# Expert-choice layers that run every expert on every token, with zero gates, in place of gathered token lists

## What was changed

`choose_tokens` and `expert_mlps` go, and `dense_experts` does the work of both in one stage. Each expert runs on all 4096 tokens, in 8 units of 512, so that a layer has 64 units. The gate of a token that an expert did not choose is zero, and VectorE multiplies by the gate and adds to x in SBUF, 128 tokens at a time. The norm stage keeps the transposed tokens in SBUF and loads the weights of all 8 experts; nothing is stored to DRAM but the final output. The steps of the search are put between the units, one in each of the first 19; since the gates are not known yet, ScalarE keeps the outputs of the first 24 units in SBUF, and VectorE adds them in with the units after those. In each unit one bias product of 512 columns stands where four of 128 columns stood. The search's arithmetic is kept, up to the mask; the ranking that numbered the chosen tokens is gone with the lists.

```diff
-def choose_tokens(nc, C, name, logits, cap, slot_id, slot_gate):
+def dense_experts(nc, C, name, x, xT_all, logits, cap, w1, b1col, w2, bias_at, out=None):
+    nch = nt // 4
+    NC = 4
+    UNITS = E * nch
+    KEPT = 3 * nch
...
+        h = st.sb("hidden", [P, 2, NC, SEQ])
+        y_kept = st.sb("y_kept", [P, KEPT, SEQ])
...
+        gates = st.sb("gates", [P, nt, E])
...
+        adds_after, total = {}, 0
+        for n in range(KEPT, UNITS):
+            total += 4
+            adds_after[n] = total
+            if n - KEPT < KEPT:
+                total += 4
+                adds_after[n - KEPT] = total
+
+        def wait_y_bank(pe, n):
+
+            if n < 2:
+                return
+            if n - 2 < KEPT:
+                pe.wait_ge(s_kept, n - 1)
+            else:
+                pe.wait_ge(s_acc, adds_after[n - 2])
...
+            @block.tensor
+            def _(pe):
+                def first(n):
+                    e, c = divmod(n, nch)
+                    for j in range(NC):
+                        if n:
+                            pe.wait_ge(s_gelu, (n - 1) * NC + j + 1)
+                        pe.matmul(ps[:, j, :], w1[:, e, j * P:(j + 1) * P], xT_all[:, c * SEQ:(c + 1) * SEQ],
+                                  start=True, stop=True).then_inc(s_h, 1)
+
+                def second(n):
+                    e = n // nch
+                    pe.wait_ge(s_gelu, n * NC + NC)
+                    wait_y_bank(pe, n)
+                    bank = ps[:, 4 + n % 2, :]
+                    pe.matmul(bank, C["ones_bf"][0:3, :],
+                              spread(C["bias_rows"][:, bias_at + e * D:bias_at + (e + 1) * D], 4, 1),
+                              start=True, stop=False, skip_group_check=True)
+                    for k in range(4):
+                        for j in range(NC):
+                            mm = pe.matmul(bank[:, k * P:(k + 1) * P], h[:, n % 2, j, k * P:(k + 1) * P],
+                                           w2[:, e, j, :], start=False, stop=False, skip_group_check=True)
+                    mm.then_inc(s_y, 1)
...
+                def search(k):
+                    if k == 0:
...
+                    elif k <= DIGITS:
+                        pe.wait_ge(s_cnt, 3 * k)
+                        pe.matmul(p_sum, C["one_expert"][:, :], cnt[:, :], start=True, stop=True).then_inc(s_sum, 1)
...
+                for n in range(UNITS):
+                    first(n)
+                    if n >= 1:
+                        search(n - 1)
+                        second(n - 1)
+                second(UNITS - 1)
...
+                for n in range(UNITS):
+                    e = n // nch
+                    if n >= 2:
+                        act.wait_ge(s_y, n - 1)
+                    for j in range(NC):
+                        act.wait_ge(s_h, n * NC + j + 1)
+                        act.activation(h[:, n % 2, j, :], ps[:, j, :], ACT.Gelu, bias=b1col[:, e, j:j + 1])\
+                           .then_inc(s_gelu, 1)
+                    if 1 <= n <= KEPT:
+                        act.wait_ge(s_y, n)
+                        act.activation(y_kept[:, n - 1, :], ps[:, 4 + (n - 1) % 2, :], ACT.Copy).then_inc(s_kept, 1)
...
+                step(dve.scalar_tensor_tensor(gates[:, :, :].rearrange("p t e -> p e t"), score[:, :, :], 0.5,
+                                              pos[:, :, :], ALU.mult, ALU.mult))
+
+                def add_unit(n, src):
+
+                    e, c = divmod(n, nch)
+                    for k in range(4):
+                        t = c * 4 + k
+                        before = adds_after.get(last.get(c), 0)
+                        if before:
+                            dve.wait_ge(s_acc, before - 3 + k)
+                        dve.scalar_tensor_tensor(x[:, t, :], src[:, k * P:(k + 1) * P], gates[:, t, e:e + 1], x[:, t, :],
+                                                 ALU.mult, ALU.add).then_inc(s_acc, 1)
+                    last[c] = n
+
+                last = {}
+                for n in range(KEPT, UNITS):
+                    dve.wait_ge(s_y, n + 1)
+                    add_unit(n, ps[:, 4 + n % 2, :])
+                    if n - KEPT < KEPT:
+                        dve.wait_ge(s_kept, n - KEPT + 1)
+                        add_unit(n - KEPT, y_kept[:, n - KEPT, :])
...
-def expert_mlps(nc, C, name, x, xn_rows, acc_rows, slot_id, slot_gate, W1, b1col, W2, bias_at, out=None):
...
                 if out is not None:
-                    sp.dma_start(out, acc_rows).then_inc(s_back, 16)
-                else:
-                    sp.dma_start(x[:, :, :], acc_rows.rearrange("(t p) d -> p t d", p=P)).then_inc(s_back, 16)
-                sp.wait_ge(s_back, 16)
...
-        xn_rows = nc.dram_tensor("xn_rows", [nt * P, D], F32, kind="Internal").ap()
-        acc_rows = nc.dram_tensor("acc_rows", [nt * P, D], F32, kind="Internal").ap()
...
-                slot_id = t.sb("slot_id", [P, 8, 8], U32)
-                slot_gate = t.sb("slot_gate", [P, 8, 8])
+                xT = t.sb("xT_all", [P, nt * P])
+                w1, w2 = t.sb("w1", [P, 8, 4 * D]), t.sb("w2", [P, 8, 4, D])
                 b1col = t.sb("b1col", [P, 8, 4])
-                norm_stage(nc, C, name + "n", x, router=wr[:, :], logits=logits, norm_to_dram=xn_rows,
-                           x_to_dram=acc_rows, loads=[(b1col[:, :, :], a["c_fb1"])])
-                choose_tokens(nc, C, name + "c", logits, 1024, slot_id, slot_gate)
-                expert_mlps(nc, C, name + "m", x, xn_rows, acc_rows, slot_id, slot_gate, a["F1"], b1col, a["F2"],
-                            BIAS_AT["b2"], out)
+                norm_stage(nc, C, name + "n", x, xT_all=xT, router=wr[:, :], logits=logits, loads=[
+                    (w1[:, :, :], a["F1"].rearrange("e d f -> d e f")),
+                    (w2[:, :, :, :].rearrange("f e c d -> f (e c) d"),
+                     a["F2"].rearrange("e (c f) d -> f (e c) d", f=P)),
+                    (b1col[:, :, :], a["c_fb1"])])
+                dense_experts(nc, C, name + "m", x, xT, logits, 1024, w1, b1col, w2, BIAS_AT["b2"], out)
```

More of the change, by code:

```diff
@@ L516, in choose_tokens @@
         room = st.sb("room", [P, E])
-        chosen = st.sb("chosen", [P, E, nt], BF16)
         PAD = nt // 2
@@ L520, in choose_tokens @@
         pos = st.sb("position", [P, E, nt])
[L521 to L537, removed]
@@ L547, in choose_tokens @@
[L547 to L552, removed]
-        with nc.Block() as block:
[L556 to L580, removed]
@@ new lines, in dense_experts @@
+        gates = st.sb("gates", [P, nt, E])
+        s_exp, s_shift, s_dve, s_loop = st.sem("exps"), st.sem("shifted"), st.sem("dve_chain"), st.sem("search_chain")
+        s_score, s_turned, s_halves = st.sem("score_ready"), st.sem("score_turned"), st.sem("halves_ready")
+        s_cnt, s_sum, s_eq, s_pre = st.sem("count_ready"), st.sem("sum_ready"), st.sem("mask_ready"), st.sem("prefix_ready")
+        s_h, s_gelu, s_y = st.sem("hidden_ready"), st.sem("gelu_ready"), st.sem("y_ready")
+        s_kept, s_acc, s_out = st.sem("y_kept"), st.sem("y_added"), st.sem("out_stored")
@@ new lines, in dense_experts @@
+        p_sum, p_half, p_sum2 = ps[:, 6, 0:3], ps[:, 6, 8:8 + 2 * E], ps[:, 6, 32:32 + E]
+        p_turn = ps[:, 7, 0:2 * P]
+        p_pre, p_tot = ps[:, 7, 0:E * nt], ps[:, 7, 256:256 + E * nt]
+        adds_after, total = {}, 0
[12 more added lines that the diff above has]
+                pe.wait_ge(s_acc, adds_after[n - 2])
@@ new lines, in dense_experts @@
+        with nc.Block() as block:
+            @block.tensor
[22 more added lines that the diff above has]
+                    if k == 0:
+                        pe.wait_ge(s_score, 3)
+                        for g in range(2):
+                            mm = pe.transpose(p_turn[:, g * P:(g + 1) * P],
+                                              score_g[:, g, :, :].rearrange("p e t -> p (e t)"), C["ident"][:, :])
+                        mm.then_inc(s_turned, 1)
+                    elif k <= DIGITS:
+                        pe.wait_ge(s_cnt, 3 * k)
+                        pe.matmul(p_sum, C["one_expert"][:, :], cnt[:, :], start=True, stop=True).then_inc(s_sum, 1)
+                    elif k == DIGITS + 1:
+                        pe.wait_ge(s_halves, 1)
+                        pe.matmul(p_half, C["ones"][:, :], half_of[:, :, :].rearrange("p k e -> p (k e)"),
+                                  start=True, stop=True).then_inc(s_sum, 1)
+                    elif k == DIGITS + 2:
+                        pe.wait_ge(s_cnt, 3 * DIGITS + 1)
+                        pe.matmul(p_sum2, C["ones_bf"][:, :], n_above[:, :], start=True, stop=True).then_inc(s_sum, 1)
+                    elif k == DIGITS + 3:
+                        pe.wait_ge(s_eq, 1)
+                        m = equal[:, :, :].rearrange("p e t -> p (e t)")
+                        pe.matmul(p_pre, C["upto_bf"][:, :], m, start=True, stop=True)
```

(214 more changed lines are left out.)

48 lines of the change are left out of this document (5 added, 43 removed).

## What the kernel has to compute

```python
def _L1_ffn_ref(x, Wr, W1, b1, W2, b2):
    xt = x.reshape(N, D)
    scores = jax.nn.softmax(xt @ Wr, axis=-1)
    G, idx = jax.lax.top_k(scores.T, k)          # each expert takes its k best tokens
    X_in = xt[idx]
    h = jax.nn.gelu(jnp.einsum('ekd,edh->ekh', X_in, W1) + b1[:, None, :], approximate=False)
    X_e = jnp.einsum('ekh,ehd->ekd', h, W2) + b2[:, None, :]
    contrib = (G[..., None] * X_e).reshape(E * k, D)
    return jnp.zeros((N, D), dtype=x.dtype).at[idx.reshape(-1)].add(contrib).reshape(B, S, D)
...
x = x + 0.5 * _L1_ffn_ref(_layernorm(x), ...)
```

## Baseline

| what | value |
|---|---|
| median time, 3 runs | 2162.89 us (2160.94 to 2163.03) |
| span of the profiled execution | 2152.9 us |
| PE busy | 1550.3 us (72%) |
| DVE, ACT, POOL busy | 1149.8, 873.4, 894.5 us |

### One profiled run, no edit

One profiled execution on the slowest core, in us unless ns is written; L12 is line 12 of the kernel. 1 busy time (PEld: TensorE's weight loads), 2 busy tenths in 40 slices (PEclk: granted clock), 3 DMA queues, 4 the chain that ended last, 5 costly groups with the idle time before them and its releaser, 6 DMA issues. The chain is left out here.

```text
span 2152.9 us, 42219 instructions
## 1 busy us (share of the span) xinstructions
PE 1550.3 (72%) x11456; PEld 917.3 (43%) x11472; DVE 1149.8 (53%) x3365; ACT 873.4 (41%) x1849; POOL 894.5 (42%) x1434
## 2 busy tenths in 40 slices
PE   3964899999787227876167999988598796029774
PEld 1332455555333014544034666644365463025543
DVE  5555777777546691110646777737587404771110
ACT  2534566666544142111153666646254232043110
POOL 3532344444244036877014555530244010047775
PEclk9977999999898658888588999977799898559887
DMA  1007011111002002333262111105332002003333
GB/s 50 0 5 264 25 38 38 38 42 33 1 10 66 13 1 67 60 60 45 55 234 54 46 45 51 47 2 183 99 115 73 10 0 79 0 28 63 60 60 65
DMA packets 131099, 119.73 MB, mean 56 GB/s; under 512 B 16499, under 2 KB 118264, under 8 KB 130986
## 3 DMA queue, kind: packets, MB, share of 16 engines
q1 hardware_dynamic: 108490, 102.00, 15.2%
q0 software_dynamic: 22528, 16.79, 5.8%
HBM read 63.31 MB, written 56.62 MB: 56 GB/s over the span
## 5 line engine op out<-in xcount | busy, mean ns | idle before, releaser
L1575 DVE TENSOR_REDUCE attw_minus_max<-attw_banks 128x1 f32<-128x384 f32 (+1 forms) x512 | 222.3, 485 | 68.6 <-PE attw_banks L1387 62.3
L1540 ACT ACTIVATE attw_weights<-attw_banks 128x384 f32<-128x384 f32 (+1 forms) x512 | 196.1, 435 | 92.3 <-PE attw_banks L1403 92.1
L1347 POOL TENSOR_SCALAR_AFFINE_SELECT attw_weights<-attw_weights 128x256 f32<-128x256 f32 x384 | 149.8, 406 | 191.0 <-ACT attw_weights L1540 190.3
L1575 DVE TENSOR_REDUCE two_minus_max<-two_banks 128x2 f32<-128x512 f32 (+1 forms) x256 | 154.7, 622 | 80.4 <-PE two_banks L1387 72.2
L1347 POOL TENSOR_SCALAR_AFFINE_SELECT two_weights<-two_weights 128x512 f32<-128x512 f32 x224 | 137.3, 634 | 140.0 <-ACT two_weights L1540 140.0
L1381 PE MATMUL attw_banks<-attw_k_rows,attw_q_rows 112*128 112x384 bf16 (+1 forms) x512 | 156.4, 306 | 37.4 <-DMA attw_k_rows<-k_stack 32.1
L1540 ACT ACTIVATE two_weights<-two_banks 128x512 f32<-128x512 f32 (+1 forms) x256 | 138.2, 541 | 88.1 <-PE two_banks L1403 87.2
L1403 PE MATMUL attw_banks<-attw_q_rows,attw_k_rows 118*128 118x384 bf16 (+1 forms) x512 | 154.2, 305 | 7.5 <-DMA attw_q_rows<-attw_max_rows 4.5
L1381 PE MATMUL two_banks<-two_k_rows,two_q_rows 112*128 112x256 bf16 (+1 forms) x512 | 93.3, 264 | 24.9 <-DMA two_k_rows<-k_stack 23.6
L846 POOL DMA_INDIRECT acc_rows<-ffn1m_y,ffn1m_ids_added x64 | 100.3, 1567 | 21.9 <-issue 19.4
L846 POOL DMA_INDIRECT acc_rows<-ffn0m_y,ffn0m_ids_added x64 | 100.0, 1562 | 22.0 <-issue 19.1
(11 more groups left out here) (532 smaller groups left out, 3693.7 us busy)
## 6 DMA issues: line engine op xcount, KB each, us to landing
two_q_rows<-q_stack SPq DMA_DIRECT2D x128, 96.0 KB, 2.2
two_k_rows<-k_stack SPq DMA_DIRECT2D x128, 96.0 KB, 2.3
attw_q_rows<-q_stack SPq DMA_DIRECT2D x64, 96.0 KB, 2.2
attw_k_rows<-k_stack SPq DMA_DIRECT2D x64, 96.0 KB, 2.2
q_stack<-two_parts SPq DMA_DIRECT2D x16, 384.0 KB, 2.6
k_stack<-two_parts SPq DMA_DIRECT2D x16, 384.0 KB, 3.0
acc_rows<-all_x SPq DMA_DIRECT2D x2, 2048.0 KB, 9.3
ffn0m_w<-in_F SPq DMA_DIRECT2D x16, 256.0 KB, 3.1
```

The source lines that it names most:

```text
L1347: ins = pool.affine_select(out=o, in_=o, compare_op=ALU.is_ge, fill=0.0, base=base, pattern=[[0, per2], [over_q, P]], channel_multiplier=o ...
L1540: act.activation(pt[:, (g * U2 + n) % NB, hh * per1 * w:(hh + 1) * per1 * w] .rearrange("p (h w) -> p h w", w=w), src, ACT.Exp, scale=SCAL ...
L1575: dve.tensor_reduce(nmax[:, g % 2, i, at:at + per1], ps[:, (g * U1 + n) % 3, :].rearrange("p (m w) -> p m w", w=W)[:, :, 0:w], AXX, ALU.ma ...
```

## A guess before measuring

Taken as bound by a chain of stages before and TensorE after: 512 us of units, 27.5 norm, 5 start and 5 tail make about 550 us a layer; 2163 + 2 x 193 = 2549 us, between 2520 and 2600; slower 0.97.

## Measured

The kernel now needs 14.7% more time.

| | median (us) | lowest to highest |
|---|---|---|
| before | 2161.91 (4 runs) | 2155.73 to 2163.03 |
| after | 2481.45 (4 runs) | 2467.05 to 2485.74 |

The ratio is 1.1473, with a 95% interval of 1.1434 to 1.1511: the kernel is 320 us slower. The profiled executions differ by 331 us (2484.0 against 2152.9).

A forecast was written before the change was run, and what follows sets the result against it.

The forecast's parts named there:

- The main cause of the slowdown: Expert layers: TensorE sets the end with 64 f32 units of 8.0 us, 512 us; a layer about 550 us, 193 more.
- The norm stage: Start of each expert layer: 27.5 us, with 4 MB of weights estimated to land within it.
- The hidden search: Threshold search of some 47 us, 3.1 us a digit, hidden at one digit per unit of 8 us.
- The unit, the term that was mis-sized: One dense expert unit: 8.42 us less 0.64 for four short bias products plus 0.22 for a wide one, 8.0 us.
- The strongest counter-case: 128-column products stop waiting for weight loads and stream like 512-column ones: a unit of 7.1 us, kernel 2433 us.
- Start and tail: Each expert layer: 5 us for a start at the lower clock, 5 us for a tail of adds and store.
- The way up that the prediction named: Expert layers: 500 us of unbroken f32 work could be granted less clock than 62 us were; no size given.

## Afterwards

### Why the prediction was wrong in its range and right in its direction

**The main cause of the slowdown.** It was forecast as such, and holds: the dense units keep TensorE busy for longer than the chain of stages took that they replace. Each expert now runs on every token, which makes 64 units of two f32 products a layer where there were 16, and TensorE does them without a hole: in the last expert-choice layer it is busy for 482.49 of 483.40 us, at a mean granted clock of 1.00. 64 units of 7.52 us are 481 us. What they replaced (search, lists, gathers, 16 units and scatters) took 357.2 - 27.4 = 330 us (27.4 is the norm stage), with TensorE busy for about half of it (6.17 + 14.61 + 154.83 = 176 us in the first layer). With two of the eight experts left out the layers got 119 us shorter, 7.4 us for each unit, and the kernel took 2231.5 us instead of 2481.5. At 7.52 us a unit a layer of 357 us would allow (357.2 - 27.3 - 5.7) / 7.52 = 43 units (5.7 us is what is left of a layer besides norm and units), about five experts on all tokens, and there are eight.

**The norm stage.** That the weights of all experts land within it was an estimate, and it held: 27.3 us, against 27.4 before.

**The hidden search.** The prediction put the threshold search, a step between two units, at no cost. That held: the units with a step in them took 7.54 us, against 7.52. Put ahead of all units, the search made the two layers 49.4 and 48.6 us longer, so hiding it is worth 98 us of the layers' time. The kernel got only 77 us slower by it (2558.0 us; 67 us in the traces), as the attention block between the layers was 31 us shorter in that run's trace; what goes with its length is told below.

**The unit, the term that was mis-sized.** This is the step that failed. The prediction took the 8.42 us of a unit in the dense MLP of the kernel before, subtracted four bias products at the 0.16 us from the start of one to the next product, added one wide one at an estimated 0.22, and had 8.0 us. Measured were 7.52. The 0.16 us is only the part of the cost that stands between those two starts. A bias product over three rows also holds up the start before it and the one behind it by about 0.1 us each: the f32 passes start every 0.11 us, but the last one before the bias and the first one behind it take 0.21 each, so that a short bias costs 0.35 us. The wide one costs 0.51: 0.31 from its start to the next, and the same two delays. By these 8.42 - 4 x 0.35 + 0.51 = 7.53. With the four short products put back the unit took 8.42 us and the kernel 2583.9 us. The error is (8.0 - 7.52) x 128 units = 61 us, most of the 75 by which the two layers were forecast too long (386 us more than before, where the traces have 154.3 + 157.1 = 311).

**Why it costs that.** The three rows do it, not the type. Four bf16 products of 128 columns over all 128 rows (ones by zeros) in place of the bias gave a unit of 7.45 us, less than the one wide three-row bias; four f32 products over three rows gave 9.44, with no change of type in the stream. That the zeros made it fast is unlikely: a search product of real numbers over 128 rows, in bf16 between f32 passes, started 0.43 us after the wide pass before it, the rate of these passes without it, and the three-row bias starts 0.53 us after it. In the traces the weight load of a 128-row product starts 0.11 us before the product, while the pass before it still runs, and that of a three-row product starts together with it, within 0.005 us. That the late load is what the delay comes from is read from these starts; no run separated the two. The Trainium skill, "TensorE: Matmul & The Clock Gate", "Step-by-step: what each phase is for", says that TensorE pulls a weight load ahead of running products where the row groups don't conflict or where the load goes to the background buffer. The traces agree that loads are pulled ahead: loads over 128 rows were, among products over 128, and a load over three rows among them was not. What refuses it no run here shows.

**The strongest counter-case, half right.** The prediction named it as the way to the other side that the 128-column products stop waiting for their weight loads and stream as the wide ones do (7.1 us a unit, 2433 us), and said that nothing in the rows pointed to it. In the dense MLP before, those passes already started every 0.11 us between two biases, 0.107 being the rate of the wide ones. I had read the 1.09 us from a first pass to the next bias as eight slow passes; it was eight fast ones and two delays at the ends. The starts of single passes would have shown it; the merged rows hide it.

**Start and tail.** 10 us were put down for a layer, for a start at the lower clock and a tail of adds and store. In the last layer 514.3 - 27.3 - 64 x 7.52 = 5.7 came, in the first, which stores nothing, 512.2 - 27.7 - 481.3 = 3.2: 11 us of the 75. No unit started at the lower clock, as it had risen 12 us before the first unit, during the norm stage's own matmuls, in both layers. The way up that the prediction named, less clock for 500 us of unbroken f32 work, did not come either.

**What the prediction left out.** It had the code outside the two layers as constant. The second attention block, unchanged, took 774.7 us instead of 754.9, and this hid part of the error above: 75 us too much for the layers and 20 too little for the block leave 55 in the traces (386 forecast, 331 measured), and 68 in the times (2549 against 2481), since the profiled execution of after was the longest of its four and that of before (2152.9) a short one. Its length follows the time that it spends at half clock: 743.6 us with 136.5 us at half clock, 774.7 us with 218.5, and five other kernels with the same block within 1.3 us of the line between. The matmuls are the same 5472, and TensorE is busy with them for 606 us in the first case and 642 in the second, while the other engines' busy times agree within 2 us. One trace of each kernel does not tell how much of the 31 us belongs to the kernel and how much to the single execution: the four executions of after alone have spans from 2465.4 us at a mean granted clock of 0.940 to 2484.0 at 0.932. The Trainium skill says in the same page, in "Part 1: The HAM clock gate (the 'warmup' mystery)", that the window over which TensorE's activity is judged runs freely and does not start with the kernel, and that the cold start varies from run to run. The runs agree that the cost varies; that the window runs freely none of them shows. The page puts the cost of the ramp under 1% of a typical kernel's span; here, where the clock falls and rises many times within the block, the difference between two traces alone is more, 31 of 2484 us or 1.3%. Why the time at half clock differs stays open: that it is the moment at which the block meets that window is argued, and no run set it on purpose.

### What to carry to other kernels

Before work on a sparse choice is replaced by work on everything, divide the time of the sparse path by the price of one dense unit on the engine that will be saturated: here 357 us a layer paid for 43 units of 7.52 us, and 64 were needed, so that hiding a search of some 49 us could not save it. In a dense stream of matmuls, a small product over few rows costs several times its own columns (0.35 us for 128 columns, 0.11 over all 128 rows); give it one wide product (7.52 us a unit against 8.42), or try it over all the rows, which was run here only with zeros, and price it from start to start of the passes around it. And where a change shifts what comes before a part that lets TensorE's clock fall, allow at least the 1.3% of the span that came here before a small difference is put down to the edit.

### What was unexpected of the hardware

- A product over three rows between products over 128 starts 0.1 us late, and so does the second of the f32 passes behind it: 0.35 us in all for 128 bf16 columns, 0.51 us for 512. The same product over 128 rows in bf16 costs 0.11 us, by (7.45 - 7.01) / 4, where 7.01 = 7.52 - 0.51 is the unit without a bias. The change between bf16 and f32 is therefore not what makes the three-row product dear: of the 0.11 us, 0.06 are the product's own (2304.11 to 2304.17) and 0.05 come behind it.
- In f32 a three-row product of 128 columns is dearer still: (9.44 - 7.01) / 4 = 0.61 us.
- TensorE was granted its full clock all through 483 us of unbroken f32 products, in both layers.
- The same attention block took 743.6 to 774.7 us in the traces of seven kernels, along with 136.5 to 218.5 us at half clock.
